# A decoder layer on one core: centred weights, biases in a freed row, and a scan over heads

## The diff under test

In the two attentions, activations are kept with mean zero. The output weights and bias of the first attention are centred once; a column of 1/128 beside the weights of q, k and v yields the mean of x, which is subtracted with the residual; the rows of `VW` are centred by a product with `centre` in place of their transposition. So the two norms need only a mean square, which ScalarE takes with an accumulating `Square`, in place of `bn_stats` and `bn_aggr` on VectorE and four small GpSimd operations in place of eight. Since a centred row sums to zero, row 127 of x1T is replaced by ones and the last row of `G`'s weights by the query bias, in place of a separate bf16 product with `crow`, which three transfers had filled. The features of q and k are now ordered (dimension, head); the sum over heads is a VectorE scan that restarts by a multiplier of zero at each head 0. Products that use q or k in the order (head, dimension) now read them with a step of 16 elements. The addition of the carried part moves from VectorE to TensorE. The order in every engine's loop is new, and a tile takes nine of TensorE's rounds in place of eight (q, k, v in round t + 6, logits in round t + 15). The cross attention's query weights are loaded earlier; the expert weights no longer wait for `csT_sb`.

```diff
-            sp.wait_ge(S["csT_sb"], 1)
-            sp.wait_ge(S["crow_zero"], 1)
-            for k in range(3):
-                sp.dma_start(crow[k:k + 1], c_partsT[:, k, :]).then_inc(S["crow_ld"], 16)
...
-                        last = nc.tensor.transpose(ps[5 + b % 2][:, t * D:(t + 1) * D], vwT[:, b, t * P:(t + 1) * P], ident)
+                        last = mm(ps[5 + b % 2][:, t * D:(t + 1) * D], vwT[:, b, t * P:(t + 1) * P], centre, start=True, stop=True)
...
+                    pe.wait_ge(S["sblk_ready"], sums(t))
+                    mm(ps[4][:, 0:D], qk[:, t % 3, D:2 * D], vn[:, t % NVN, 0:D], start=t % TPB == 0, stop=True,
+                       skip_group_check=True).then_inc(S["s_ps"], 1)
...
+                    wait(pe, S["out_ready"], t)
+                    mm(ps[3][:, 0:D], qT[:, t % 2, :], sblk[:, t % 2, :], start=True, stop=False).then_inc(S["inter_ps"], 1)
...
-                    mm(ps[3][:, 0:P], qkT[:, t % 2, P:2 * P], cumul, start=True, stop=True).then_inc(S["kc_ps"], 1)
...
-                    mm(ps[5][:], x1T[:, t % 2, :], G[:, b, :], start=True, stop=False)
-                    last = mm(ps[5][:].rearrange("p (h m) -> p h m", m=M), onesb, crow[:, :, b * M:(b + 1) * M],
-                              start=False, stop=not first)
...
+                    last = mm(ps[5][:], x1T[:, t % 2, :], G[:, b, :], start=True, stop=not first)
...
+                    pe.wait_ge(S["red_ready"], t + 1)
+                    mm(ps[3][:, 0:D], ident, red[:, t % 2, 0:D], start=False, stop=True).then_inc(S["comb_ready"], 1)
...
+                    ac.wait_ge(S["y2_ready"], t + 1)
+                    act_f(squares[:], y2[:, t % 2, :], ACT.Square, scale=float(D) ** -0.5,
+                          accum_out=var2[:, t:t + 1]).then_inc(S["var2_ready"], 1)
...
+                    ac.wait_ge(S["y1_ready"], t + 1)
+                    act_f(squares[:], y1[:, t % 2, :], ACT.Square, scale=float(D) ** -0.5,
+                          accum_out=var1[:, t:t + 1]).then_inc(S["var1_ready"], 1)
...
+            g.memset(x1T[P - 32:P], 1.0).then_inc(S["ones_row"], 1)
...
+            g.memset(head_steps[:], 1.0).then_inc(S["steps_one"], 1)
+            pool.wait_ge(S["steps_one"], 1)
+            g.memset(head_steps[:, :, 0:1], 0.0).then_inc(S["steps_ready"], 1)
...
+            def scores_weights():
+
+                pool.wait_ge(S["ld_wq"], 16)
+                g.tensor_tensor(wq_sb[:, :, 0:D - 1], wq_sb[:, :, 0:D - 1],
+                                wq_sb[:, :, D - 1:D].broadcast_to([P, NPAIR, D - 1]), ALU.subtract).then_inc(S["wq_sub"], 1)
+                pool.wait_ge(S["wq_sub"], 1)
+                pool.wait_ge(S["ld_bias"], 16)
+                g.tensor_copy(wq_sb[:, :, D - 1:D], bias_sb[:, 2 * NPAIR:3 * NPAIR].unsqueeze(2)).then_inc(S["wq_ready"], 1)
...
+                    pool.wait_ge(S["feat"], t + 1)
+                    wait(pool, S["u0_ps"], t - 1)
+                    g.tensor_tensor(kv[:, t % 2, :].rearrange("p (e h d) -> p e h d", e=DH, d=DH),
+                                    qk[:, t % 3, D:2 * D].rearrange("p (d h) -> p h d", d=DH).unsqueeze(1)
+                                    .broadcast_to([P, DH, H1, DH]),
+                                    vn[:, t % NVN, 0:D].rearrange("p (e h) -> p e h", e=DH).unsqueeze(3)
+                                    .broadcast_to([P, DH, H1, DH]), ALU.mult).then_inc(S["kv_ready"], 1)
...
-                    g.tensor_tensor(negm1[:, t % 4, :], mv1[:, t % 4, 0:1], neg1, ALU.mult)
+                    g.tensor_tensor(ve1[:, t:t + 1], var1[:, t:t + 1], eps, ALU.add).then_inc(S["ve1_ready"], 1)
                     pool.wait_ge(S["ve1_ready"], t + 1)
-                    g.tensor_tensor(rs1[:, t % 4, :], ve1[:, t % 4, :], half, ALU.pow).then_inc(S["rs1_ready"], 1)
-                    pool.wait_ge(S["rs1_ready"], t + 1)
-                    g.tensor_tensor(nb1[:, t % 4, :], rs1[:, t % 4, :], negm1[:, t % 4, :], ALU.mult).then_inc(S["nb1_ready"], 1)
...
+                v.tensor_reduce(wob_sum[:], wob_sb[:], AX.X, ALU.add).then_inc(S["wob_sum"], 1)
+                dv.wait_ge(S["wob_sum"], 1)
+                STT(wob_sb[:], wob_sum[:].unsqueeze(2).broadcast_to([P, 2, D]), -1.0 / D, wob_sb[:], ALU.mult, ALU.add
+                    ).then_inc(S["wob_ready"], 1)
...
             def q_times_sum(t, lo, n):
 
-                q = qk[:, t % 3, 0:D].unsqueeze(1).broadcast_to([P, n, D])
-                return TT(qu[:, t % 2, lo * D:(lo + n) * D].rearrange("p (e a) -> p e a", a=D),
-                          u_ps[:, lo * D:(lo + n) * D].rearrange("p (e a) -> p e a", a=D), q, ALU.mult)
-
...
+                q = qk[:, t % 3, 0:D].rearrange("p (d h) -> p h d", d=DH).unsqueeze(1).broadcast_to([P, n, H1, DH])
+                return TT(qu[:, t % 2, lo * D:(lo + n) * D].rearrange("p (e h d) -> p e h d", h=H1, d=DH),
+                          u_ps[:, lo * D:(lo + n) * D].rearrange("p (e h d) -> p e h d", h=H1, d=DH), q, ALU.mult)
...
-                    v.bn_stats(st[:, 1, t % 2, :], y2[:, t % 2, :]).then_inc(S["st2_ready"], 1)
...
+                    dv.wait_ge(S["feat"], t + 1)
+                    wait(dv, S["qd_ready"], t - 1)
+                    v.tensor_tensor_scan(ks[:, t % 2, :], head_steps[:].rearrange("p d h -> p (d h)"), qk[:, t % 3, D:2 * D], 0.0,
+                                         ALU.mult, ALU.add).then_inc(S["ks_ready"], 1)
...
+                    dv.wait_ge(S["u1_ps"], t + 1)
+                    q_times_sum(t, 4, 4).then_inc(S["qu_ready"], 1)
...
+                    STT(y1[:, t % 2, :], ps[7][:, P:P + D], vn[:, t % NVN, D:D + 1], xb_all[:, t, :], ALU.subtract, ALU.add
+                        ).then_inc(S["y1_ready"], 1)
+                t = s - 7
...
+                    wait(dv, S["red_ready"], t - 1)
+                    TT(by_dim(qu[:, t % 2, DH * D:NE]), ks[:, t % 2, :].rearrange("p (d h) -> p d h", d=DH),
+                       qk[:, t % 3, 0:D].rearrange("p (d h) -> p d h", d=DH), ALU.mult).then_inc(S["qd_ready"], 1)
...
-                    TT(ps[3][:, 2 * P:2 * P + D], ps[3][:, 2 * P:2 * P + D], red[:, t % 2, 0:D], ALU.add).then_inc(S["comb_ready"], 1)
...
-                    v.bn_aggr(mv1[:, t % 4, :], st[:, 0, t % 2, :]).then_inc(S["var1_ready"], 1)
...
-    wqkv = np.concatenate([a["L0_attn_Wq"], a["L0_attn_Wk"], wv1], axis=1)
+    by_dim = lambda w: w.reshape(D, H1, DH).transpose(0, 2, 1).reshape(D, D)
+    wv1 = by_dim(a["L0_attn_Wv"])
+    wqkv = np.concatenate([by_dim(a["L0_attn_Wq"]), by_dim(a["L0_attn_Wk"]), wv1,
+                           np.full((D, 1), 1.0 / D, wv1.dtype)], axis=1)
...
-    c[:, C_BLK:C_BLK + P] = (i // DH) == (j % H1)
-    c[:, C_CUM:C_CUM + P] = (i // DH <= j // DH) & (i % DH == j % DH)
+    c[:, C_BLK:C_BLK + P] = (i % H1) == (j % H1)
+    c[:, C_CEN:C_CEN + P] = (i == j) - 1.0 / D
```

More of the change, by code:

```diff
@@ L52 @@
 C_BLK = C_TRI + P
-C_CUM = C_BLK + P
-C_REV = C_CUM + P
+C_CEN = C_BLK + P
+C_HALF = C_CEN + P
+C_EPS = C_HALF + 16
+C_NEG = C_EPS + 1
+C_EPSZ = C_NEG + 1
+C_REV = C_EPSZ + 1
 C_IOTA = C_REV + P
@@ L59 @@
 C_DUMMY = C_TOK + NPK
[L60 to L64, removed]
+NCONST = C_DUMMY + NSLOT
+NVN = 6
 Z_BANK = (None, None, 5, 5, 6, 6, 7, 2)
@@ L156, in decoder_layer @@
         y2 = sb("y2", [P, 2, D])
[L157 to L167, removed]
+        squares = sb("squares", [P, D])
+        var1 = sb("var1", [P, NT])
+        var2 = sb("var2", [P, NT])
+        ve1 = sb("ve1", [P, NT])
+        ve2 = sb("ve2", [P, NT])
+        rs1 = sb("rs1", [P, NT])
+        rs2 = sb("rs2", [P, NT])
         x1 = sb("x1", [P, TPB, D])
@@ L317, in head_product @@
                           t[r, h % NPAIR, :], start=True, stop=True)
[L319 to L336, removed]
             def context_scores(k):
                 pe.wait_ge(S["kt_sb"], 1)
-                if k == 0:
-                    pe.wait_ge(S["ld_wq"], 16)
+                pe.wait_ge(S["wq_ready"], 1)
                 wait(pe, S["g_sb"], k)
@@ L363, in context_value_rows @@
                 pe.wait_ge(S["vwt_sb"], 2)
+                pe.wait_ge(S["ld_const"], 16)
                 wait(pe, S["vw_sb"], k)
@@ L366, in context_value_rows @@
                     for t in range(KT4):
-                        last = nc.tensor.transpose(ps[5 + b % 2][:, t * D:(t + 1) * D], vwT[:, b, t * P:(t + 1) * P], ident)
+                        last = mm(ps[5 + b % 2][:, t * D:(t + 1) * D], vwT[:, b, t * P:(t + 1) * P], centre, start=True, stop=True)
                 last.then_inc(S["vw_ps"], 1)
[L370 to L374, removed]
-                t = s - 7
+            for s in range(NT + 15):
+                if s == 8:
+                    context_value_heads()
+                if s == 8:
+                    context_scores(1)
+                t = s - 15
+                if live(t):
+                    if t == 0:
+                        pe.wait_ge(S["ld_router"], 16)
+                    pe.wait_ge(S["x2t_sb"], t + 1)
```

(221 more changed lines are left out.)

278 lines of the change are left out of this document (52 added, 226 removed).

## The program it belongs to

```python
def layernorm(x):
    return (x - x.mean(-1)) / sqrt(x.var(-1) + 1e-5)

# 1. causal linear attention, 16 heads of 8
Q, K, V = feature(x @ Wq), feature(x @ Wk), x @ Wv      # feature: x + 1 if x > 0 else exp(x)
Z = 1 / (einsum('bhtd,bhtd->bht', Q, cumsum(K, axis=1)) + 1e-6)   # axis 1 of [b, h, t, d]: over the heads
out = causal_dot_product(Q, K, V) * Z[..., None]        # Q[t] @ sum of K[s]^T V[s] over s <= t
x = layernorm(x + out @ Wo + bo)
# 2. cross attention to 32 context rows, 16 heads of 64, with biases bq, bk, bv, bo
x = layernorm(x + softmax(mask((x @ Wq + bq) . (ctx @ Wk + bk)) / 8) @ (ctx @ Wv + bv) @ Wo + bo)
# 3. mixture of 8 experts, the best 2 of each token, SwiGLU with F = 352
x = layernorm(x + experts(x))
```

## The kernel as it stood

| | before |
|---|---|
| median of 3 runs | 291.34 us |
| profiled execution | 295.52 us, span 293.7 us |
| busy PE, DVE, POOL, ACT | 82%, 61%, 60%, 47% of the span |
| first product of q, k, v | at 17.95 us |
| last logits copied | at 146.63 us |
| start of the expert loop's first product | at 165.33 us |

### Profiler output for the unedited kernel

How to read it: one execution, slowest core, us unless ns; L and a number is a source line. 1 busy time by engine, 2 the same in 40 slices (tenths; PEclk the granted TensorE clock), 3 DMA queues, 4 the chain that set the end, 5 groups by cost and what they waited for, 6 DMA issues and landing times.

```text
span 293.7 us, 5313 instructions
## 1 busy us (share of the span) xinstructions
PE 239.5 (82%) x1518; PEld 185.3 (63%) x1523; DVE 180.0 (61%) x478; ACT 139.5 (47%) x359; POOL 174.8 (60%) x264
## 2 busy tenths in 40 slices
PE   0799999999999999886402499999999999895760
PEld 0785655666666666664301399888888888784360
DVE  0147999999999999987489573333333333331461
ACT  1023555555555666445325356656565555550041
POOL 2026486687677777665304747777777777773070
PEclk9998999999999999999755589999999999998695
DMA  6960680000000000000000101121111111221923
GB/s 215 334 182 2 263 384 2 0 10 20 9 10 9 11 9 12 9 19 9 27 0 2 36 18 48 55 54 54 45 54 54 45 54 54 51 47 37 264 77 90
DMA packets 16241, 19.61 MB, mean 67 GB/s; under 512 B 2432, under 2 KB 13568, under 8 KB 15968
## 3 DMA queue, kind: packets, MB, share of 16 engines
q1 hardware_dynamic: 12864, 12.73, 13.2%
q0 software_dynamic: 2496, 5.12, 6.7%
q10 hardware_dynamic: 864, 1.56, 1.6%
HBM read 14.73 MB, written 4.65 MB: 66 GB/s over the span
## 4 chain that ended last, share of the span: by engine, by line
PE 39%; POOL 22%; DVE 16%; issue 9%; DMA 8%; ACT 2%; SPq 1%; ACTq 0%; POOLq 0%; DVEq 0%; another core or an unknown queue 0%
POOL expert_rows L781 10%; POOL xg L786 10%; PE bank L458 4%; PE bank L390 4%; PE bank L421 4%; DMA early<-in_wv 3%; PE bank L411 3%; PE bank L490 3%; DVE qu L873 2%; DMA xg<-x_rows,src_row 2%; PE bank L448 2%; PE bank L316 2%; PE bank L520 2%; DMA early<-expert_rows 2%; PE bank L530 2%
## 5 line engine op out<-in xcount | busy, mean ns | idle before, releaser
L1048 DVE TENSOR_TENSOR qu<-kv,bank 128x384 f32<-128x384 f32 x39 | 21.6, 554 | 55.9 <-PE bank L530 55.3
L781 POOL DMA_INDIRECT expert_rows<-yx,dst_row x39 | 39.5, 1014 | 15.9 <-issue 10.7
L786 POOL DMA_INDIRECT xg<-x_rows,src_row x39 | 38.6, 991 | 16.8 <-issue 11.0
L760 POOL TENSOR_TENSOR kv<-qk,vn 128x1024 f32<-128x1024 f32 x16 | 31.6, 1972 | 21.7 <-DVE qk L950 21.7
L688 ACT ACTIVATE early<-wgu_sb 128x768 f32 x39 | 32.9, 843 | 20.4 <-issue 14.2
L538 PE MATMUL bank<-wdn_sb,qu 128*128 x234 | 35.5, 288 | 1.5 <-DVE yx L1043 0.6
L520 PE MATMUL bank<-xgT,early 128*128 128x128 f32 x234 | 34.9, 287 | 0.7 <-ACT xgT L696 0.5
L530 PE MATMUL bank<-xgT,early 128*128 128x128 f32 x234 | 33.4, 280 | 0.0
L538 PEld LDWEIGHTS bank<-wdn_sb,qu 128*128 128x128 f32 x234 | 29.1, 191 | 6.2 <-issue 5.6
L520 PEld LDWEIGHTS bank<-xgT,early 128*128 128x128 f32 x234 | 30.5, 199 | 2.7 <-issue 2.7
L692 ACT ACTIVATE kv<-bank 128x384 f32<-128x384 f32 x39 | 19.2, 491 | 25.6 <-PE bank L520 25.6
(11 more groups left out here) (173 smaller groups left out, 505.7 us busy)
## 6 DMA issues: line engine op xcount, KB each, us to landing
wgu_sb<-in_wgu SPq DMA_DIRECT2D x1, 3072.0 KB, 10.3
early<-expert_rows SPq DMA_DIRECT2D x8, 256.0 KB, 4.8
wdn_sb<-in_wdn SPq DMA_DIRECT2D x1, 1536.0 KB, 13.3
x_all<-in_xn SPq DMA_DIRECT2D x4, 256.0 KB, 7.8
x_rows<-x_all SPq DMA_DIRECT2D x16, 64.0 KB, 1.5
out_rows<-early SPq DMA_DIRECT2D x4, 256.0 KB, 2.3
xT_sb<-in_xT SPq DMA_DIRECT2D x3, 256.0 KB, 7.8
xg<-x_rows,src_row POOLq DMA_INDIRECT x39, 2.5
```

The lines of the kernel that those rows point to most:

```text
L760: g.tensor_tensor(kv[:, t % 2, :].rearrange("p (e h d) -> p e h d", e=DH, d=DH), qk[:, t % 3, D:2 * D].rearrange("p (h d) -> p h d", d=DH) ...
L781: g.indirect_dma_start(y_dram, bass.IndirectOffsetOnAxis(ap=dst_row[:, t:t + 1], axis=0), yx[:, t % UNR, :], None).then_inc(y_scattered[t ...
L786: g.indirect_dma_start(xg[:, j % UNR, :], None, x2_dram, bass.IndirectOffsetOnAxis(ap=src_row[:, j:j + 1], axis=0)).then_inc(xg_loaded[j % ...
L1048: TT(aT[:, sl, :], sg[:, sl, :], ps[1][:, 0:FP], ALU.mult).then_inc(S["a_ready"], 1)
```

## Forecast, written ahead of the run

TensorE and VectorE were taken to bound the pipeline, both full at about 6.5 us per tile. 291.3 - 3 (sixteen periods) - 3 (start) + 2 (drain) gave 287.5 us, rounded up, range 281 to 295 us.

## On the chip

The changed kernel takes 312.2 us against 292.0 us: the ratio is 1.066, with a 95% interval of 1.060 to 1.071. Both times are medians of four runs. It is slower, outside the predicted range.

The account below looks back on a forecast made before the run.

Parts of the forecast that it names:

- What bounds the pipeline: Attention pipeline: TensorE and VectorE both full at about 6.5 us per tile, so both must lose work.
- The scan at 0.43 us: VectorE, per tile: the new scan costs 0.43 us, part of the about 0.65 us gained.
- VectorE's 1.0 us lost and 0.65 us gained per tile: VectorE loses statistics, carried addition and part of a product, gains scan and a 128-element product: 0.35 us less per tile.
- The strided reads at 0.55 us: VectorE reading q in steps of 16 elements: 0.55 us more per tile, a risk of which half was counted.
- TensorE's 0.4 us less per tile: TensorE loses bias product, k's sum passes and a transposition, gains most carried additions: 0.4 us net per tile.
- The start and the ninth round: Start gains about 3 us from no bias chain and sooner q, k, v; ninth round loses 2 us in the drain.
- The strongest way to a slower kernel, 298 us: Strided reads slow VectorE and GpSimd's product, period up 0.5 us: 298 us; slower by over 2% had chance 0.14.

## Looking back

### Why the prediction was wrong

**The main cause, which was not in the prediction.** VectorE's new scan over the heads reads two SBUF operands, the multipliers and k, and in fifteen of sixteen tiles it was issued after GpSimd had begun its product of k and v and before that had ended. It then did not finish until that product had ended, and VectorE, already the fullest engine, stood still for it. A scan of 0.42 us lasted 2.26 us in the median, 31.4 us for sixteen instead of 6.7 us. With nothing changed but that GpSimd's product waits for the scan, each scan took 0.42 us and the kernel 291.6 us instead of 312.2 us. That is 20.6 us less, as much as the whole measured slowdown (312.2 - 292.0 = 20.2 us); as ratios to the kernel before, each taken beside it, 1.066 (1.060 to 1.071) became 0.992 (0.988 to 0.996). The Trainium skill, SBUF — State Buffer, section "Who interferes with whom", says that a VectorE instruction with two SBUF inputs contends with a GpSimd instruction that reads SBUF, and that the one that comes second waits. The traces agree: all fifteen scans that began inside GpSimd's product ended 0.28 us after it, a 128-element product of two SBUF tiles issued inside it took 1.44 us instead of 0.37 us, and a reduction of one tile beside it kept its 1.33 us. Where a scan began 0.08 us before GpSimd's product, in the kernel with the old order of q and k, it took 0.41 us and the product 2.10 us instead of 1.97 us.

**What bounds the pipeline: right.** The prediction held that both TensorE and VectorE were full, with 19.89 and 19.46 us of 20, at about 6.5 us per tile; the period measured 6.7 us. Afterwards VectorE alone sets the period, with 20.00 us of 20, and TensorE falls to 15.94 us. The period is then VectorE's work for a tile, waits that count as busy included.

**The scan at 0.43 us: the step that failed.** The prediction priced it by the scan of the same size in the routing stage, 426 ns. That scan had no GpSimd work beside it:

```profile
151.38 0.43 DVE L991 TENSOR_TENSOR_SCAN scan<-c,tot 128x128 f32<-128x128 f32 x1
...
155.54 3.18 POOL L770 TENSOR_TENSOR tilesel<-tilesel,c 128x1248 f16<-128x1248 f16 x1 [10.97 <-DVE tilesel L1007]
```

The duration was right for an engine left alone (0.42 us, measured) and low by 1.8 us per tile for the place it was put in. The prediction asked what each instruction costs and not what runs on GpSimd at that moment. The trace of the kernel before held the sign already: in the routing, a VectorE product of two SBUF tiles, 1024 elements, took 1.22 us when it began before GpSimd's product of 1248 elements and 3.29 us when it began inside it. In the attentions, the product of a tile's sum with its factor Z (`on_t<-red,Z`, both operands in SBUF) took 0.80 us when it began inside GpSimd's product of k and v, and 0.27 to 0.28 us in the other three tiles in which it reads so:

```profile
30.64 1.97 POOL L760 TENSOR_TENSOR kv<-qk,vn 128x1024 f32<-128x1024 f32 x1 [1.54 <-DVE qk L950]
...
31.95 0.80 DVE L897 TENSOR_TENSOR on_t<-red,Z 128x128 f32<-128x128 f32 x1
```

**VectorE's 1.0 us lost and 0.65 us gained per tile: the difference right.** With the block on the scan and the strides both removed (and the scan then not summing over the heads) the kernel took 280.7 us, and the period was 6.2 us with VectorE full; 19.46 us of 20 at a period of 6.7 us is 6.5 us per tile before, and 6.5 - 1.0 + 0.65 = 6.15 us. The two parts were not measured apart; the new product of 128 elements, counted at 0.29 us, took 0.37 us.

**The strided reads at 0.55 us: the mechanism right, the size somewhat low.** A product of q with 512 of the sums took 0.66 us before, 1.02 us with q read in steps of 16 elements, and 0.68 us when the order was put back: 0.7 us for the two of a tile. The prediction counted half of its own 0.55 us and took 3 us off for the sixteen periods. With the block removed and the strides kept, the period was 6.9 us against 6.7 us, and from the first reduction to the last it took 97.9 us against 96.0 us: a loss of 2 us. GpSimd's product grew by the same cause from 1.97 to 2.48 us, and a blocked scan waits for that too. Putting the order back alone, in a kernel whose scan then no longer sums over the heads, took it to 299.1 us, 13 us less than the changed kernel and still 2.0% above before.

**TensorE's 0.4 us less per tile: about right, and without effect.** TensorE's 19.89 us of 20 were 6.6 us per tile before; with the block and the strides both removed its 19.85 us of 20 were 6.1 us. In the changed kernel it was not the bound.

**The start and the ninth round: 5 us too little.** The prediction expected 3 us of gain at the start and 2 us of loss in the drain, 1 us of gain in all. The first reduction came 5.2 us earlier, and from the last reduction to the last logits took 0.9 us less. Together they gave 6 us back, which is why the loss is 17 us at the last logits and not the 23 us that the tiles between them lost.

**Without the block the time would have been in the range, and not by the sum.** The 291.6 us of the kernel with only the wait moved lie between 281 and 295 us. They come from a gain at the start that was larger than expected and from periods that gained nothing; that the two errors cancel is luck.

**The strongest way to a slower kernel, 298 us, named the smaller cause.** It let the period grow by 0.5 us through strides. The period grew by 2.1 us, of which the blocked scan is the larger part: with it removed and the strides kept the period was 6.9 us, with the strides removed and the block kept it was 8.0 us.

**What stays open.** That two SBUF operands are what matters on VectorE is shown for another instruction, the product of a tile's sum with Z. In the changed kernel it ran beside the same GpSimd product of 512 elements with either operand: it took 0.42 us with both operands in SBUF and 0.28 us with one of them in PSUM. A scan with one operand in PSUM was not run. Every GpSimd product here both reads and writes SBUF, so no run shows which of the two blocks.

### What to carry to other kernels

Before an instruction goes to VectorE, look at whether it reads two SBUF tiles and at what GpSimd does at that point of the round: its cost there is the rest of GpSimd's instruction and most of its own length behind it (0.28 us of a scan of 0.42 us). A duration taken from another stage holds only if its neighbours are the same. Where such a pair can't be avoided and GpSimd has time to spare, as here (busy for 11.00 us of 20), order the long GpSimd instruction behind the short one of VectorE; one changed wait gave 20.6 us. And an engine with spare time is not free of effect when it gets slower, if another engine can wait on it without a semaphore.

### What the runs showed of the hardware

The block appears in no list of waits: the scan counts as busy for its whole 2.26 us, and VectorE's idle time is zero. It is seen only in the spread of one instruction's durations (0.42 to 2.43 us for the same operands) and in ends that keep a fixed distance, here 0.28 us, on two engines.

The distance goes with the instruction's own length: 0.28 us for the scan of 0.42 us, 0.25 us for the product `qu<-ks,qk` of 0.37 us, 0.15 us for the product with Z of 0.28 us, 1.08 us for the routing's product of 1024 elements, 1.22 us long. In each case it is 0.12 to 0.14 us less than the instruction takes alone.

Reads of q in steps of 16 float32 elements (64 bytes) cost VectorE 0.34 us more on 512 elements (1015 against 678 ns), and reads of k in such steps cost GpSimd 0.5 us more on 1024 (2478 ns against 1971 ns with the wait moved as well; the 1996 ns with the order alone put back hold two products that a scan delayed). The Trainium skill, GPSIMD Engine Reference, section 7 ("Performance pitfalls for Q7 kernels"), gives 50% more per element for GpSimd code that reads SBUF in steps over 8 bytes. This product of two operands, one of them strided, grew by 26%.
